# Attention: the products of exponentials and values in two halves of 256 columns, at two places of TensorE's order

## The edit

Each group of products with the values, except the first of every eight, is issued in two halves of 256 columns: columns 0 to 255 where the whole group stood (i % 4 == 2), columns 256 to 511 one pair of units later (i % 4 == 0). The projections qk, vp and op are written as two halves too, but both at the same i; for vp and op these are the same instructions as before, for qk the one product of 512 columns becomes two of 256. Some pieces move by one or two steps of i in the order of TensorE, ScalarE and VectorE.

```diff
--- before.py
+++ after.py
@@ -857,32 +857,32 @@
                     for i in range(0, 64, 2):
                         exp(64 * b + i)
                         exp(64 * b + i + 1)
+                        if b and i == 4:
+                            ovc(b - 1, 1)
                         if b + 2 < NB and i == 4:
                             ht(b + 2)
-                        if b:
-                            if i == 2:
-                                ovc(b - 1, 1)
-                            if i == 12:
-                                otr(b - 1)
+                        if b and i == 12:
+                            otr(b - 1)
                         if i == 22:
                             rows(b, 1)
-                        if b + 2 < NB:
-                            if i in (28, 36):
-                                qk(b + 2, (i - 28) // 8)
-                            if i == 44:
-                                v(b + 2)
-                        if i == 34:
+                        if b + 2 < NB and i == 28:
+                            qk(b + 2, 0)
+                        if b + 2 < NB and i == 36:
+                            qk(b + 2, 1)
+                        if b + 2 < NB and i == 44:
+                            v(b + 2)
+                        if i == 36:
                             ovc(b, 0)
-                        if b and i == (40 if b < NB - 1 else 34):
+                        if b and i == (42 if b < NB - 1 else 34):
                             features(b - 1)
                         if b and i == (48 if b < NB - 1 else 38):
                             logits(b - 1)
+                        if b + 1 < NB and i == 54:
+                            rows(b + 1, 0)
                         if b in (4, 6) and i == 38:
                             act_exp(e, k, b // 2 - 2)
                         if b == NB - 1 and i == 46:
                             act_exp(e, k, 2)
-                        if b + 1 < NB and i == 54:
-                            rows(b + 1, 0)
                 ovc(NB - 1, 1)
                 otr(NB - 1)
 
@@ -949,15 +949,14 @@
                         n = 64 * b + i + LEAD
                         if n < NU:
                             mxr(n // 2)
-                        if b:
-                            if i == 8:
-                                otk(b - 1, 1)
-                            if i == 16:
-                                xo(b - 1)
-                            if i == 18:
-                                k.wait_ge("x_a", b - 1)
-                                dve_bn(e, k, "f", b - 1)
-                        if i == 40:
+                        if b and i == 6:
+                            otk(b - 1, 1)
+                        if b and i == 18:
+                            xo(b - 1)
+                        if b and i == 18:
+                            k.wait_ge("x_a", b - 1)
+                            dve_bn(e, k, "f", b - 1)
+                        if i == 44:
                             otk(b, 0)
                         if b in (4, 6):
                             g = b // 2 - 2
@@ -1021,17 +1020,25 @@
                     k.wait_ge(*(("z", b) if b else ("z0",)))
                     transposes(bank_a(("hT", b)), Z[:].rearrange("p t n -> p (t n)")).then_inc(*k.inc("zt_mm", b))
 
-                def qk(b, i):
+                def qk(b, i, parts=(0, 1)):
                     k.wait_ge("weff")
                     k.wait_ge("hT", b)
-                    o = bank_a(("qf", b, i))
-                    e.matmul(PS[:, o, :], Ws[i][:], hT[:], start=True, stop=True).then_inc(*k.inc("qk_mm", b, i))
-
-                def vp(b):
-                    o = bank_a(("v_ok", b))
-                    for t in range(4):
+                    if 0 in parts:
+                        bank_a(("qf", b, i))
+                    o = bank["qf", b, i]
+                    for c in parts:
+                        m = e.matmul(PS[:, o, 256 * c:256 * c + 256], Ws[i][:], hT[:, 256 * c:256 * c + 256], start=True, stop=True)
+                    if 1 in parts:
+                        m.then_inc(*k.inc("qk_mm", b, i))
+
+                def vp(b, parts=(0, 1)):
+                    if 0 in parts:
+                        bank_a(("v_ok", b))
+                    o = bank["v_ok", b]
+                    for t in range(2 * parts[0], 2 * parts[-1] + 2):
                         m = e.matmul(PS[:, o, t * P:(t + 1) * P], hT[:, t * P:(t + 1) * P], Wv[:], start=True, stop=True)
-                    m.then_inc(*k.inc("v_mm", b))
+                    if 1 in parts:
+                        m.then_inc(*k.inc("v_mm", b))
 
                 def mxt(b, hf):
                     k.wait_ge("parts", b, hf)
@@ -1062,17 +1069,19 @@
                     e.matmul(PS[:, o, :], K[r, b % 3, h // 2, kt * P:(kt + 1) * P], Q[r, b % 3, h // 2, :],
                              start=True, stop=True).then_inc(*k.inc("exp_mm", n))
 
-                def pv(m):
+                def pv(m, c):
                     b, g, kt = m // 16, m // 4 % 4, m % 4
                     k.wait_ge("oz")
                     k.wait_ge("v_ok", b)
                     k.wait_ge("exp", 4 * m + 3)
                     if m and m % 8 == 0:
                         k.wait_ge("ov", m // 8 - 1)
+                    n = slice(256 * c, 256 * c + 256) if m % 8 else slice(0, 512)
                     for j in range(4):
-                        p = e.matmul(PS[32 * j:32 * j + 18, PVB, :], pair_rows(b, g, j, kt), E[:, m % 4, j, :],
-                                     start=(m % 8 == 0), stop=(m % 8 == 7))
-                    p.then_inc(*k.inc("pv_mm", m))
+                        p = e.matmul(PS[32 * j:32 * j + 18, PVB, n], pair_rows(b, g, j, kt), E[:, m % 4, j, n],
+                                     start=(m % 8 == 0), stop=(m % 8 == 7 and c == 1))
+                    if c or m % 8 == 0:
+                        p.then_inc(*k.inc("pv_mm", m))
 
                 def mod_row(x):
 
@@ -1105,14 +1114,17 @@
                     k.wait_ge("otok", b, 1)
                     transposes(bank_a(("oT", b)), otok[:].rearrange("p t n -> p (t n)")).then_inc(*k.inc("ot_mm", b))
 
-                def op(b):
+                def op(b, parts=(0, 1)):
                     k.wait_ge("oT", b)
                     k.wait_ge("wog", b)
-                    o = bank_d(("x_a", b))
-                    for t in range(4):
+                    if 0 in parts:
+                        bank_d(("x_a", b))
+                    o = bank["x_a", b]
+                    for t in range(2 * parts[0], 2 * parts[-1] + 2):
                         m = e.matmul(PS[:, o, t * P:(t + 1) * P], oT[:, t * P:(t + 1) * P], WoG[:, b % 2],
                                      start=True, stop=True)
-                    m.then_inc(*k.inc("op_mm", b))
+                    if 1 in parts:
+                        m.then_inc(*k.inc("op_mm", b))
 
                 k.wait_ge("cs")
                 pe_mod_cols(e, k, 0, W["wmod0"])
@@ -1146,36 +1158,48 @@
                             maxima((n + LEAD) // 2)
                         expu(n + 1)
                         if i % 4 == 2 and n > 2:
-                            pv(n // 4 - 1)
+                            pv(n // 4 - 1, 0)
+                        if i % 4 == 0 and n > 4 and (n // 4 - 2) % 8:
+                            pv(n // 4 - 2, 1)
                         if b + 2 < NB and i == 4:
                             zt(b + 2)
-                        if b:
-                            if i == 8:
-                                ho(b - 1, 1)
-                            if i == 12:
-                                ot(b - 1)
-                            if i == 16:
-                                op(b - 1)
+                        if b and i == 6:
+                            ho(b - 1, 1)
+                        if b and i == 12:
+                            ot(b - 1)
+                        if b and i == 16:
+                            op(b - 1, (0,))
+                        if b and i == 16:
+                            op(b - 1, (1,))
                         if i == 22:
                             mxt(b, 1)
-                        if b + 2 < NB:
-                            if i in (28, 36):
-                                qk(b + 2, (i - 28) // 8)
-                            if i == 44:
-                                vp(b + 2)
-                        if i == 40:
+                        if b + 2 < NB and i == 28:
+                            qk(b + 2, 0, (0,))
+                        if b + 2 < NB and i == 28:
+                            qk(b + 2, 0, (1,))
+                        if b + 2 < NB and i == 36:
+                            qk(b + 2, 1, (0,))
+                        if b + 2 < NB and i == 36:
+                            qk(b + 2, 1, (1,))
+                        if b + 2 < NB and i == 44:
+                            vp(b + 2, (0,))
+                        if b + 2 < NB and i == 44:
```

(12 more changed lines are left out.)

## The program it belongs to

```python
def _L0_attn_ref(x, Wq, bq, Aq, Bq, Wk, bk, Ak, Bk, Wv, bv, Av, Bv, Wo, bo, Ao, Bo):
    # N, S = 8, 512; HEADS = 16; HEAD_DIM = 8
    Q = _lora_linear(x, Wq, bq, Aq, Bq).reshape(N, S, HEADS, HEAD_DIM)
    K = _lora_linear(x, Wk, bk, Ak, Bk).reshape(N, S, HEADS, HEAD_DIM)
    V = _lora_linear(x, Wv, bv, Av, Bv).reshape(N, S, HEADS, HEAD_DIM)
    energy = jnp.einsum('nqhd,nkhd->nhqk', Q, K) / jnp.sqrt(jnp.float32(HEAD_DIM))
    attn = jax.nn.softmax(energy, axis=-1)
    out = jnp.einsum('nhqk,nkhd->nqhd', attn, V).reshape(N, S, EMBED)
    return _lora_linear(out, Wo, bo, Ao, Bo)
```

## Where the time went without the edit

| | before |
|---|---|
| median of 3 runs | 990.94 us (987.78 to 991.86) |
| profiled execution: time, span | 985.41 us, 983.6 us |
| granted TensorE clock, mean | 0.901 |
| PE busy | 838.4 us (85%) |
| DVE busy | 740.5 us (75%) |
| ACT busy | 622.4 us (63%) |
| PE, expu tiles (L1062), 512 | 168.4 us |
| PE, maxima tiles (L1046), 512 | 145.1 us |
| PE, products with values (L1073), 1024 | 144.9 us |
| DVE, reductions (L896), 256 | 305.6 us, and 58.8 us idle before them |
| ACT, exponentials (L808), 512 | 272.5 us, and 69.9 us idle before them |

### One profiled run, no edit

One profiled execution on the slowest core, in us unless ns is written; L12 is line 12 of the kernel. 1 busy time (PEld: TensorE's weight loads), 2 busy tenths in 40 slices (PEclk: granted clock), 3 DMA queues, 4 the chain that ended last, 5 costly groups with the idle time before them and its releaser, 6 DMA issues.

```text
span 983.6 us, 14029 instructions
## 1 busy us (share of the span) xinstructions
PE 838.4 (85%) x4566; PEld 458.8 (47%) x4566; DVE 740.5 (75%) x1530; ACT 622.4 (63%) x1095; POOL 501.6 (51%) x800
## 2 busy tenths in 40 slices
PE   5599999999988988887896999999848469978885
PEld 4232233323222222221575877887634257767774
DVE  6588888888998879854485788888668578956771
ACT  2128888888866877585574776767526726455662
POOL 4703473828264755364652277766756055752211
PEclk9559999999998999897697999999958779888997
DMA  6834646556456473121114366666160000000000
GB/s 199 188 112 132 162 142 143 154 130 194 91 151 144 129 177 113 55 93 42 59 37 176 111 222 245 216 244 214 72 234 16 17 0 1 1 1 23 11 22 32
DMA packets 45076, 110.77 MB, mean 113 GB/s; under 512 B 7806, under 2 KB 20606, under 8 KB 39494
## 3 DMA queue, kind: packets, MB, share of 16 engines
q1 hardware_dynamic: 39436, 98.33, 33.9%
q0 software_dynamic: 4992, 10.36, 3.1%
q10 hardware_dynamic: 576, 1.19, 0.4%
HBM read 57.65 MB, written 51.03 MB: 110 GB/s over the span
## 4 chain that ended last, share of the span: by engine, by line
PE 48%; DVE 17%; POOL 15%; issue 10%; ACT 6%; DMA 3%; SPq 1%; POOLq 0%; DVEq 0%; ACTq 0%
PE PS L1073 11%; POOL yd L1278 9%; PE PS L1062 8%; PE PS L1046 6%; DVE mx L896 5%; PE PS L319 2%; PE PS L320 2%; PE PS L321 2%; PE PS L1028 1%; PE PS L1083 1%; PE PS L1017 1%; ACT E L808 1%; PE PS L2405 1%; PE PS L2406 1%; PE PS L2407 1%
## 5 line engine op out<-in xcount | busy, mean ns | idle before, releaser
L896 DVE TENSOR_REDUCE mx<-PS 128x2 f32<-128x1024 f32 x256 | 305.6, 1220 | 58.8 <-PE PS L1046 57.6
L808 ACT ACTIVATE E<-PS 128x512 f32<-128x512 f32 x512 | 272.5, 598 | 69.9 <-PE PS L1062 67.7
L1062 PE MATMUL PS<-Q,K 51*128 51x512 bf16 x512 | 168.4, 402 | 12.5 <-ACT E L808 7.0
L1046 PE MATMUL PS<-K,Q 48*128 48x512 bf16 x512 | 145.1, 416 | 24.5 <-DVE mx L896 15.8
L1073 PE MATMUL PS<-E,V 128*18 128x512 f32 x1024 | 144.9, 641 | 0.0
L1278 POOL DMA_INDIRECT yd<-yt,goes x92 | 97.9, 1064 | 42.1 <-issue 23.2
L1062 PEld LDWEIGHTS PS<-Q,K 51*128 51x128 bf16 x512 | 37.4, 95 | 174.0 <-ACT E L808 102.3
L1442 DVE TENSOR_TENSOR Gl<-Gf,Gh 128x512 fp32r<-128x512 f32 x117 | 85.8, 747 | 23.9 <-ACT Gh L1313 20.8
L510 POOL DMA_INDIRECT xs<-HT,pos x64 | 64.0, 1000 | 74.8 <-ACT E L808 43.7
L1307 ACT ACTIVATE Gf<-PS,WR 128x512 f32<-128x512 f32 x92 | 63.4, 689 | 39.4 <-PE PS L321 38.9
L2316 DVE SCALAR_TENSOR_TENSOR cb<-ye,gt,cb 128x128 f32<-128x128 f32 x224 | 65.5, 365 | 0.0
(11 more groups left out here) (416 smaller groups left out, 1874.7 us busy)
## 6 DMA issues: line engine op xcount, KB each, us to landing
WR<-wsd SPq DMA_DIRECT2D x23, 1028.0 KB, 5.1
xs<-zero SPq DMA_DIRECT2D x8, 2112.0 KB, 7.2
wsd<-wsp SPq DMA_DIRECT2D x8, 1024.0 KB, 4.1
Q<-dqk SPq DMA_DIRECT2D x16, 384.0 KB, 5.6
K<-dqk SPq DMA_DIRECT2D x16, 384.0 KB, 8.5
HT<-xs SPq DMA_DIRECT2D x23, 264.0 KB, 4.6
dqk<-SPL SPq DMA_DIRECT2D x31, 192.0 KB, 2.8
stage<-in_w SPq DMA_DIRECT2D x9, 516.0 KB, 5.2
```

Of the source, the lines that this page charges most:

```text
L808: e.activation(E[:, m % 4, n % 4], PS[:, bank["exp", n], :], ACT.Exp).then_inc(*k.inc("exp", n))
L896: e.tensor_reduce(mx[:, 2 * s % 96:2 * s % 96 + 2], PS[:, o:o + 2, :], AX.X, ALU.max, negate=True).then_inc(*k.inc("max", s))
L1046: return e.matmul(PS[:, o + n % 2, :], Q[r, b % 3, h // 2, qt * P:(qt + 1) * P], K[r, b % 3, h // 2, :], start=True, stop=True)
L1062: e.matmul(PS[:, o, :], K[r, b % 3, h // 2, kt * P:(kt + 1) * P], Q[r, b % 3, h // 2, :], start=True, stop=True).then_inc(*k.inc("exp_mm", n))
```

## Forecast, written ahead of the run

TensorE was taken to set the pace where the change acts. 11 us on the path, 0 to 3 us for the copy, less perhaps 4 us for evening out, gave about +9 us: 999 us, range 982 to 1011.

## Timing with the edit

The edit saved 0.54% of the run time.

The kernel took 986.55 us (median of 20 runs, 979.36 to 994.25) against 991.04 us (median of 20) for the one before: a ratio of 0.9946, 95% interval 0.9928 to 0.9964. It is a little faster, where 999 us and slower had been forecast.

The account below looks back on a forecast made before the run.

Parts of the forecast that it names:

- Step 1: Products with the values: 112 of 128 groups pay the start of eight weight loads twice, 0.13 us each, 14.6 us of TensorE.
- Step 2: Attention cycles with an extra piece, bound by TensorE, about 10 or 11 of 16 per batch: 85 x 0.13 = 11 us.
- the later copy of the sums: In the attention, the copy of the sums is released later, costing 0 to 3 us in all.
- evening out: Evening out TensorE's bursts gives back perhaps 4 us, almost nothing of it in cycles without extra work.
- VectorE is the limit: Attention cycles without extra work: VectorE runs six reductions without a gap in 7.26 us, 1.21 us each, and is the limit.
- the slots with an extra piece: At i%4 = 0 the second half stands beside the extra pieces, so those slots grow longer instead of more even; no size.
- Step 3: The clock: the prediction has no term for it and gives it no size.
- The way it was said to come out faster: Attention: fixed part hidden, VectorE's 5 us idle per 40 cut by a quarter, 8 x 1.3 us, about 981 us; faster 0.25.

## Review

### Why the prediction was wrong

The prediction said 999 us, slower, and the kernel took 986.6 against 991.0. Its sum, about 9 us more, held only the schedule of the attention, taken at one clock. In that schedule the cost turned out near nothing, and the gain lies in the clock.

**The main cause.** The time is saved in the last of the eight batches and just behind it, where TensorE runs long at 1.2 GHz in the kernel before and mostly at 2.4 GHz in the changed one. From unit 48 of the last batch to the last exponential the kernel before took 13.5 us in both of its profiles, 13 of them at the low clock; the changed one 9.9 and 9.1 us with 3 and 0. From there to the first gelu of the experts, where the change only splits the last group of products, it was 73.4 and 74.3 us (24 and 25 at the low clock) against 68.4 and 68.2 (7 and 7). Together that is 9.6 us. The mean granted clock of whole runs says the same: 0.900 in 45 runs of the kernel before, 0.909 in 20 of the changed one and again in six that were timed beside 23 of those 45 (mean 991.6 against 997.4 us). Among the 20 a run is 5.3 us shorter for each 0.01. That a clock of this kind can be the cause, and not a companion, is shown by the kernel before with four useless products put into a 4.2 us stop of TensorE at that place: no low clock behind the stop until the experts, the two stretches at 9.2 and 70.4 us, clock 0.914, and the kernel 1.09% faster (0.80 to 1.39%), with ScalarE's wait at that place as long as before (3.77 us).

The changed order makes this stop shorter or removes it, and the ten profiles of all kernels fall in two sets by it. The table has the longest stop of TensorE between unit 40 of the last batch and the last exponential, and the time at the low clock from that stop (from unit 48 where there is none) to 18 us behind the last exponential. In the changed kernel's first profile the stop is the second line here (timeline, TensorE):

```profile
456.92 0.39 PE L1069 MATMUL PS<-Q,K 51*128 51x512 bf16 x1
460.02 0.47 PE L1069 MATMUL PS<-Q,K 51*128 51x512 bf16 x1 [2.72 <-ACT E L808]
```

The "one move" is that of two pieces of the last batch, the transposes and the division of the first half of the heads, by four units.

| kernel | longest stop, us | at 1.2 GHz behind it, us |
|---|---|---|
| before, two profiles | 4.18, 4.17 | 27, 34 |
| before, with the one move | 3.09 | 31 |
| before, with the halves apart | 3.67 | 24 |
| changed, with the one move taken back | 3.77 | 17 |
| changed, two profiles | 2.72, under 0.7 | 3, 0 |
| changed, halves in one place | 1.81 | 3 |
| changed, groups whole | under 0.7 | 0 |
| before, stop filled | under 0.7 | 0 |

Three of these without a long stop (the second profile of the changed kernel, the one with its halves in one place, the one with its groups whole) had 7 to 10 us at the low clock just ahead of unit 48 instead, which is less than what they were spared. The stop and the low clock go together here; that filling the stop takes the low clock away was tried once, in the kernel before.

The Trainium skill, "TensorE: Matmul & The Clock Gate", Part 1, puts it as "the default state is throttled, and activity releases the throttle". By that rule idle stops cost more than their own length, and the runs agree: stops of 4.18 and 4.17 us were followed by 27 and 34 us at the low clock in the two profiles of the kernel before, and by none where the stop was filled.

**Step 1, 0.13 us more for a group in two halves: the number came true, the reason only in part.** The prediction took the start of a group's eight weight loads and let every split group pay it twice. A half holds TensorE 0.56 us and a whole group 0.99, so two halves cost 0.13 us more. But it isn't the eight further instructions: with the halves directly one behind the other the sixteen took 0.99 us. The price is paid only where the group is broken off and something stands between.

**Step 2, 11 us of it on the path: wrong in size.** The prediction let 85 cycles of four units pay 0.13 us each, took 0 to 3 us for the later copy of the sums and gave about 4 us back for evening out. Batches 1 to 3, all at full clock, take 46.8 us before and 47.0 after, 0.2 us more, where 11 us over eight batches make 1.4 and the whole sum of 9 us makes 1.1; and batch 0, partly at the low clock, is 1.4 us shorter. What the sum had wrong:

- "VectorE is the limit" in a cycle without extra work, so that evening out brings almost nothing there, was wrong. The prediction read 1.21 us a reduction out of one row of six in 7.26 us and called them gapless. By the single records, four of the five starts inside are 1.14 and 1.24 us apart in turn, the longer ones behind gaps of 0.02 to 0.05 us, too small to end a row; without them, as in the changed kernel, reductions start 1.13 us apart, which allows a cycle of 2.26 us. Such a cycle went from 2.38 to 2.20 us, which is a little faster than VectorE can follow for long: it is now the limit that it was said to be. ScalarE's gap of 0.32 or 0.34 us in each such cycle went away, and TensorE's time outside the products fell by 0.31 us (2.38 less 0.99, against 2.20 less 1.12). The 0.35 and 0.31 us that the prediction took for TensorE's waits are idle times of its weight loads, which overlap the matmuls. With the groups whole and the pieces moved a batch takes 47.8 us, with the halves apart as well 47.0.
- The moved pieces were given no price except "0 to 3 us in all" for the later copy of the sums. With whole groups they cost 1.0 us in each of batches 1 to 3 (46.8 to 47.8); with the halves apart they cost nothing beside the moved copy (47.0 with all moves and with that one alone). The copy makes the next group wait: in the changed kernel its weights load after 1.22 us of idleness in the middle of a batch.
- That the slots with an extra piece grow longer instead of more even was right: in batch 2 the cycle from unit 36 went from 3.12 to 4.48 us. The quiet cycles and these together leave the 0.2 us. So evening out did not make the attention faster than it was before; it paid for the price of the halves.

**Step 3, the clock: left out, and so put at nothing.** The page before showed a mean clock of 0.901 and a row of the clock by slices of 24.6 us that falls to 7 and 6 tenths late in the attention (442 to 492 us):

```profile
PEclk9559999999998999897697999999958779888997
```

A forecast that stays within stretches at full clock can't see what a changed order does to the others. What it left out is worth about 5 us of the whole kernel (0.009 of clock at 5.3 us for each 0.01, an estimate), about all of the measured gain.

**The way it was said to come out faster** (VectorE's idle time in the attention cut by a quarter, 981 us) was wrong as well: VectorE idles 63.7 us before its reductions in the changed kernel, against 58.8 us in the one before. That the kernel came out faster is no merit of this rival.

**What keeps the clock up, and what stays open.** The runs point to the moved pieces as a set. The three kernels with all of them have the higher clock and the short stretches: the changed one (clock 0.909), the one with both halves in one place (0.912) and the one with whole groups (0.908, its profile taken from the fastest of six runs). With both halves in one place the kernel is still no faster than before (ratio 1.0032, 0.9992 to 1.0071), and with whole groups it is not shown to be (means of 995.3 and 996.4 us), as their batches take 1.0 us longer each. So in the changed kernel the halves undo what the moved pieces cost. Whether they bring a part of the clock themselves is open: with the halves apart in the old order the profile, of a slow run at 0.903, kept the low clock in the last batch (12 us of 12.0), but the mean over six runs is 0.907, which is not told apart from 0.908. The one move in the last batch did nothing for the clock in the kernel before (0.900), and the changed kernel without it kept about half of the gain (0.905). Which other move matters was not tried, nor was the stop of the changed kernel lengthened again by itself.

Nor is it settled why the changed kernel takes 85.7 and 88.6 us between gelu 45 and 91, nearly all at full clock, against 79.6 and 82.1; the other variants lay between 80.6 and 84.5, the changed kernel with one move taken back at 80.8 among them. By these profiles about 6 of the saved 10 us are given back there. Batches 4 to 6 differ by 8.6 us between two profiles of the same kernel and allow no verdict.

### What to carry to other kernels

Before costing a change in a TensorE-bound stage, mark the stretches at 1.2 GHz and the stops of TensorE ahead of them: 4 us of waiting cost some 8 us behind it here, and four spare products in the stop won 1.1%, twice what the reordering brought. Compare traces between fixed pieces of work, with the time at the low clock beside each; batches 1 to 3, at full clock, repeated to 0.1 us, but full clock alone does not make a stretch repeat (79.6 and 82.1 us for one of the experts). Where two engines both wait a little in every cycle, neither need be the limit, and a burst on one of them is worth a look.

### What the runs showed of the hardware that was not expected

- The low clock outlasted its stop by far. In the kernel before, after 4.18 us of standing, TensorE had 17.1 us at 1.2 GHz, 3.4 us at full clock and 10.2 us at 1.2 GHz again, though 16.74 of the 20 us from 455 us on are shown as busy: busy records at a low clock are long, not many (65 matmul records, 92 in the same 20 us where the stop was filled).
- Products in four groups of output partitions: eight instructions of 512 columns and sixteen of 256 columns both hold TensorE 0.99 us when they stand together, eight of 256 alone 0.56 us.
- The routing that the stop waits for contains a small VectorE operation that lasts as long as the GpSimd operation beside it. In the kernel before a copy of 128x8 elements took 2.33 us beside a GpSimd operation of 2.35 us; in the changed kernel the same copy took 0.18 us, and the operation that now met GpSimd took 2.43 us. All ten profiles have one such operation of 2.33 to 2.43 us, those without a long stop too, so this does not tell the kernels apart. First the kernel before, GpSimd and VectorE, then the changed one:

```profile
450.32 2.35 POOL L713 TENSOR_TENSOR wsp<-stage,wsp 128x1024 fp32r<-128x1024 f32 x1
450.36 2.33 DVE L431 COPY HT<-wk 128x8 f32<-128x8 f32 x1
```

```profile
453.07 0.18 DVE L431 COPY HT<-wk 128x8 f32<-128x8 f32 x1
...
454.89 2.36 POOL L713 TENSOR_TENSOR wsp<-stage,wsp 128x1024 fp32r<-128x1024 f32 x1
454.89 2.43 DVE L387 TENSOR_TENSOR wk<-wk,lg 128x64 f32<-128x64 f32 x1
```

The Trainium skill, "GPSIMD Engine Reference", section 8, says that GpSimd shares its SBUF interfaces with VectorE and that the two contend for VectorE instructions in a 2-port mode or with two SBUF inputs. The traces agree in that the VectorE operation ended with GpSimd's (452.69 and 452.67 us, 457.32 and 457.25); that moving the one out of the other's way shortens the stop was not tried.
